# Identity products on TensorE in the normalisations and the path mixing of an eight-layer network

**Trace summary.** How to read it: one execution, slowest core, us unless ns; L and a number is a source line. 1 busy time by engine, 2 the same in 40 slices (tenths; PEclk the granted TensorE clock), 3 DMA queues, 4 the chain that set the end, 5 groups by cost and what they waited for, 6 DMA issues and landing times. The chain is left out here.

```text
span 1584.0 us, 49016 instructions
## 1 busy us (share of the span) xinstructions
PE 1242.6 (78%) x19683; PEld 779.9 (49%) x19683; DVE 1066.0 (67%) x3488; ACT 786.1 (50%) x1377; POOL 383.4 (24%) x624
## 2 busy tenths in 40 slices
PE   4599999655999996999347999996496797559993
PEld 2044444440444444789221444454356784346993
DVE  5688887576788875335677888854464466665685
ACT  4156666651566666436422666666464355252233
POOL 2211111132111111535352111101114004015343
PEclk9599999865999998899675999997788697569996
DMA  3322221424222212021222222204222000031313
GB/s 94 120 78 78 80 80 40 126 62 126 78 79 81 81 39 117 29 82 37 85 96 89 82 83 83 80 13 32 19 108 55 3 0 2 1 135 39 92 33 90
DMA packets 81369, 108.08 MB, mean 68 GB/s; under 512 B 28922, under 2 KB 63418, under 8 KB 80032
## 3 DMA queue, kind: packets, MB, share of 16 engines
q1 hardware_dynamic: 59179, 62.02, 12.5%
q0 software_dynamic: 17744, 40.81, 9.3%
q10 hardware_dynamic: 4261, 2.72, 0.6%
HBM read 82.78 MB, written 24.71 MB: 68 GB/s over the span
## 5 line engine op out<-in xcount | busy, mean ns | idle before, releaser
L850 DVE CUSTOM_DVE_ANT_0 biased_scores<-scores_ps,bias_strip 128x512 f32<-128x512 f32 x768 | 498.6, 688 | 128.1 <-PE scores_ps L732 103.4
L823 ACT ACTIVATE probs_t<-scores_t_ps 128x1024 f32<-128x1024 f32 x384 | 392.8, 1023 | 173.4 <-PE scores_t_ps L784 173.1
L732 PE MATMUL scores_ps<-k_split,q_split 48*128 48x512 bf16 x768 | 282.7, 417 | 70.0 <-DMA q_split<-q_scr 55.1
L740 PE MATMUL scores_t_ps<-q_split,k_split 51*128 51x512 bf16 x768 | 252.0, 396 | 0.0
L803 PE MATMUL out_t_ps<-probs_t,v_head 128*32 128x128 f32 x6144 | 242.9, 274 | 0.1
L784 PE MATMUL scores_t_ps<-bias_rows,flip 96*32 96x512 bf16 (+14 forms) x3072 | 221.1, 360 | 0.0
L803 PEld LDWEIGHTS out_t_ps<-probs_t,v_head 128*32 128x32 f32 x6144 | 177.5, 110 | 49.7 <-issue 1.5
L732 PEld LDWEIGHTS scores_ps<-k_split,q_split 48*128 48x128 bf16 x768 | 67.3, 94 | 239.2 <-DVE neg_max L850 110.2
L261 POOL TENSOR_TENSOR x_res<-x_res,y_sub 128x512 f32<-128x512 f32 x32 | 40.9, 1277 | 248.8 <-ACT y_sub L236 248.8
L1035 POOL DMA_DIRECT2D bias_rows<-bias_parts_scr x48 | 33.3, 694 | 275.9 <-PE scores_t_ps L784 275.9
L784 PEld LDWEIGHTS scores_t_ps<-bias_rows,flip 96*32 96x32 bf16 x3072 | 46.6, 94 | 105.9 <-issue 105.9
(11 more groups left out here) (340 smaller groups left out, 2184.4 us busy)
## 6 DMA issues: line engine op xcount, KB each, us to landing
bias_strip<-bias_scr POOLq DMA_DIRECT2D x48, 448.0 KB, 3.8
bias_rows<-bias_parts_scr POOLq DMA_DIRECT2D x48, 186.0 KB, 5.0
slots<-in_slot_fill SPq DMA_DIRECT2D x2, 2405.0 KB, 15.2
q_split<-q_scr SPq DMA_DIRECT2D x93, 48.0 KB
k_split<-k_scr SPq DMA_DIRECT2D x90, 48.0 KB
q_scr<-parts SPq DMA_DIRECT2D x12, 256.0 KB, 2.1
k_scr<-parts SPq DMA_DIRECT2D x12, 256.0 KB, 2.5
paths<-in_fir SPq DMA_DIRECT2D x3, 1024.0 KB, 7.0
```

What stands on the lines that cost most here:

```text
L732: pe.matmul(s_ps[:, w, :], qs[u][rows, y * P:(y + 1) * P], ks[u][rows, y // TB * S:(y // TB + 1) * S], start=True, stop=True).then_inc(sco ...
L740: pe.matmul(st_ps[:, 2 * (g % 2) + w, :], ks[u][rows, y * P:(y + 1) * P], qs[u][rows, y // TB * S:(y // TB + 1) * S], start=True, stop=Fal ...
L823: ac.activation(probs[:, j % 2, kt, :, :], st_ps[:, 2 * (g % 2):2 * (g % 2) + 2, :], ACT.Exp, scale=-1.0).then_inc(probs_made.sem, 1)
L850: ve.tensor_tensor_reduce(out=biased[:, w, :], in0=s_ps[:, w, :], in1=reversed_row(strip[u], last), scale=1.0, scalar=3e38, op0=ALU.add, o ...
```

**Old kernel.**

- time, median of 3 runs: 1590.35 us (1590.19 to 1594.0)
- time of the profiled execution: 1585.84 us
- its span in the profile: 1584.0 us
- TensorE, matrix products busy: 1242.6 us (78%)
- VectorE busy: 1066.0 us (67%)
- ScalarE busy: 786.1 us (50%)
- GpSimd busy: 383.4 us (24%)
- mean granted clock of TensorE: 0.862

**Reference program.**

```python
x = L0_attn_x
x = x + _layernorm(_L0_attn_ref(_layernorm(x, axis=-1), ...), axis=-1)
x = x + _layernorm(_L0_ffn_ref(_layernorm(x, axis=-1), ...), axis=-1)
...
x = x + _layernorm(_L3_attn_ref(_layernorm(x, axis=-1), ...), axis=-1)
x = x + _layernorm(_L3_ffn_ref(_layernorm(x, axis=-1), ...), axis=-1)

# in _L3_attn_ref: the path mixing
paths = (short, longp, delta, v)
gate_in = jnp.concatenate([hidden_states] + [stats(p) for p in paths], -1)
hmid = jax.nn.gelu(gate_in @ gate_w1.T + gate_b1, approximate=False)
logits = hmid @ gate_w2.T + base_bias.reshape(-1)
...
probs = jax.nn.softmax(logits, -1)
...
out = sum((probs[..., i, None] * p for i, p in enumerate(paths)))
out = out * jax.lax.rsqrt(jnp.mean(out * out, -1, keepdims=True) + 1e-05) * onorm_w
```

**Modification.** A helper `warm` repeats products of the identity with the identity, 512 columns wide, into a part of PSUM that is written over later or has been read. In every normalisation with transposes four of them are placed after the first statistics of round 1, and one or two by each group of transposes. In the path mixing the first four products of the hidden layer wait for two of the four statistics of the first half, the transposes of the second half's statistics stand ahead of its four products, the exponentials of the first half ahead of the copies of the second half's statistics, and four identity products stand at the end of TensorE's program.

```diff
--- before.py
+++ after.py
@@ -38,6 +38,7 @@
 HALF = B * S // 2
 BT = REV - W
 EPS = 1e-5
+WARM = 4
 
 
 class Signal:
@@ -111,6 +112,12 @@
             signal = self.signals.pop(name)
             signal.close(n)
             self.spare.append(signal)
+
+
+def warm(net, pe, bank, n):
+
+    for _ in range(n):
+        pe.matmul(bank, net.ident[:, :], net.ident[:, :].unsqueeze(1).broadcast_to([P, TB, P]), start=True, stop=True)
 
 
 def start(net):
@@ -266,7 +273,15 @@
         if pre:
             @block.tensor
             def _(pe):
+                turned, spare = (xt_ps[:, g, :].rearrange("p (t c) -> p t c", t=TB) for g in (0, B - 1))
+                pe.wait_ge(stats_ready[1].sem, stats_ready[1].at(1))
+                warm(net, pe, spare, WARM)
                 for g in range(B):
+                    if 0 < g < B - 1:
+                        warm(net, pe, spare, 1 if logits else 2)
+                    elif g == B - 1 and not logits:
+                        pe.wait_ge(turned_act.sem, turned_act.at(1))
+                        warm(net, pe, turned, 2)
                     pe.wait_ge(normed[1].sem, normed[1].at(g + 1))
                     pe.wait_ge(normed_rest.sem, normed_rest.at(g + 1))
                     for t in range(TB):
@@ -280,6 +295,8 @@
                 if logits:
                     pe.wait_ge(turned_dve.sem, turned_dve.at(1))
                     logits(pe, B - 1)
+                else:
+                    warm(net, pe, turned, 2)
                 if line:
                     line.tensor(pe)
 
@@ -2636,15 +2653,22 @@
             pe.wait_ge(gate_in.sem, gate_in.at(16 * N_IN))
             for half in range(HALVES):
                 g = 2 * half
-                for i in range(4 * half, 4 * half + 4):
-                    hidden_x(i)
+                if half == 0:
+                    pe.wait_ge(reduced.sem, reduced.at(2))
+                    for i in range(4):
+                        hidden_x(i)
                 pe.wait_ge(reduced.sem, reduced.at((half + 1) * NP))
                 turn_stats(g)
                 turn_stats(g + 1)
+                if half:
+                    for i in range(4, 8):
+                        hidden_x(i)
                 for i in range(4 * half, 4 * half + 4):
                     hidden_stats(i)
                 logits(g)
                 logits(g + 1).then_inc(gate_logits_ready.sem, 1)
+            pe.wait_ge(rms_summed.sem, rms_summed.at(1))
+            warm(net, pe, path_ps[:, 0, :].rearrange("p (t c) -> p t c", t=TB), WARM)
 
         @block.scalar
         def _(ac):
@@ -2692,9 +2716,9 @@
                 gelu(i)
             square(1, 2)
             square(1, 3)
+            exponentials(0)
             copy_stats(2)
             copy_stats(3)
-            exponentials(0)
             for i in range(4, 8):
                 gelu(i)
             exponentials(1)
```

**Predicted.** The prediction took TensorE's idling in normalisations with transposes, which drops its clock to 1.2 GHz, and VectorE's path-mixing wait as the costs. Plus 1.4 and minus 6.5 gave -5 us, 1585 us; range 1573 to 1597.

**After the run.** The kernel needs nearly the same time, 0.31% more.

The change makes the kernel slower: 1595.57 us against 1590.19 us, both medians of nine runs. The ratio is 1.0031, with a 95% interval of 1.0017 to 1.0046.

What follows compares the result with a forecast made beforehand.

Steps and rivals of the forecast that it cites:

- the normalisations and the stages behind them together: Eight normalisations with their next stages: added products cost time, faster clock returns some; together plus 1.4 us.
- the term of the path mixing: Path mixing: earlier exponentials and first products moved next to the others, together minus 6.5 us.
- the strongest one to the other side: Seven later normalisations delayed 3 us more than the clock returns: plus 21 against minus 6.5, 1605 us; slower given 0.18.
- the next stage's start: Second normalisation: with the added products, the next stage was estimated to start 3 to 4 us later.
- the return: Stage after the second normalisation: half speed costs about 3 us, of which 1.5 could be won.
- the net: Second normalisation and its next stage together: plus 2 us.
- The lateness of the first group: Second normalisation: four opening products from 305.94 end about 6 us later, at 312 instead of 309.47.
- nearly fill the spacing of the groups: Second normalisation: two identity products by each group, 1.9 us, nearly fill the time between groups.
- The other four of that kind: Four other normalisations, whose next stage runs longer at half speed: plus 0.6 us each.
- The first normalisation: First normalisation: no cost or gain, since its clock is high.
- The two with router products: Two normalisations with router products, which get fewer added products: minus 1.5 us each.
- The wait for the exponentials: Path mixing: VectorE's 7.52 us wait shrinks by about 5.5 us; second half's logits give perhaps 2 back.

**Why the prediction was wrong.**

**The main cause.** The kernel became slower because the identity products beside each group of transposes lie on the path of the normalisation. With these products taken out and all the rest of the change kept, the kernel took 1571.75 us against 1587.74 before (ratio 0.9900, 0.9884 to 0.9917). With them it took 1595.57 (ratio 1.0031). With these products as the only change it took 1604.67 against 1590.88 (ratio 1.0094, 1.0069 to 1.0119).

**The step that failed.** The prediction reckoned the normalisations and the stages behind them together at plus 1.4 us. With the normalisations changed alone the kernel took 1602.04 us against 1590.88, so this term was about plus 11 us. In the trace of that run the eight normalisations were 20.0 us longer and the whole span 14.7, so only some 5 us came back in other stages. The sum of minus 5 us, 1585 us, had the wrong sign because of it; the term of the path mixing, minus 6.5 us, was nearly right. The measured 1595.57 us lies inside the stated range of 1573 to 1597 us, near its upper end, but the direction was wrong. The prediction had named this very way as the strongest one to the other side, the delay of the normalisations exceeding what the clock returns, and priced it at 1605 us.

**Where the term was mis-sized, in the second normalisation** (the one before the quantised layer). The prediction put the next stage's start 3 to 4 us later, the return at 1.5 us, and the net at 2. The stage became 5.1 us longer (18.21 to 23.34 us) and the return was 1.5 us (the next stage went from 6.36 to 4.87), net 3.6. The lateness of the first group, forecast at 2.5 us, was 3.0 us: the first transposes began 13.63 us after the start of the stage instead of 10.62. That was not the mistake. The mistake was to find that two products, 1.9 us, "nearly fill the spacing of the groups", to read this as harmless, and to leave the transposes out of that reckoning. Before, the groups were turned every 1.7 us or so on the average (from the first transposes at 309.47 us to the last ones at 314.49), and with two products and the transposes TensorE needs 2.15 us for each. From the first transposes to the last it took 7.1 us instead of 5.0, and these 2.1 us came on top of the 3.0. An engine that needs longer per group than the groups take to come adds its excess at each, and it can never make up a late start. With the opening four products alone the first group was 2.2 us late, the last 0.6, and the stage took 18.46 us.

**The other four of that kind** were put at plus 0.6 us each, stage and follower together, by granting each a larger return. Their normalisations became 3.4 to 4.2 us longer. The returns are smaller than that and cannot all be told from scatter. The inputs of the delta layer took 39.4 to 39.8 us in the traces with products by the groups and 41.0 to 43.1 in those without. Where projections of the attention follow, the stages were 0.6 and 1.2 us shorter in the trace of the whole change, about as much as they differ between traces of unchanged code (0.5 and 1.1 us). The dense layer returned nothing. There the first products did become faster (7.1 us instead of 8.6), but its output adds to a table that a transfer fills, and this transfer starts with the stage and took 29.7 us from issue to landing (29.0 before). The waits of the dense layer after the change, longest first (who waits, for what, total, times, longest):

```profile
DVE y_sub L1315 <- DMA y_sub<-in_ffn_b_down: 31.5, 1, 31.5
...
PE down_ps L1248 <- DVE y_sub L1315: 9.9, 1, 9.9
```

VectorE waits 31.5 us for the transfer of the table (29.8 before), and TensorE's wait behind it grew from 7.7 to 9.9 us. Faster products only wait longer there.

**The first normalisation** was counted as nothing, because its windows show a granted clock of 1.00. It became 4.8 us longer. A window of the kernel before (start and end, length, busy time of TensorE, its weight loads, VectorE, ScalarE and GpSimd, then granted clock, DMA share, GB/s) and TensorE's transposes there (start, length in us; in brackets, the idle time before and what ended it):

```profile
8.00:12.00 4.00, 0.63 (x3) 0.64 (x4) 3.83 (x25) 2.36 (x5) 0.59 (x1) 1.00 0.31 86
```

```profile
11.37 1.11 PE L273 MATMUL xt_ps_a<-ident,y_sub 128*128 128x128 f32 x4 [11.37 <-ACT y_sub L236]
13.46 1.11 PE L273 MATMUL xt_ps_a<-ident,y_sub 128*128 128x128 f32 x4 [0.97 <-ACT y_sub L236]
```

Four transposes take 1.11 us here, as long as at the granted 0.50 in the second normalisation, and 0.60 us at full speed after the change. So this stretch ran at 1.2 GHz. The 1.00 stands ahead of the first change of the clock in the record, which goes up to 1.00 at 26.7 us; durations should have been read instead. And nothing came back: TensorE waits 4.81 us between this normalisation and the next stage, before and after, and that stage's first products took 3.75 us after the change against 3.41. The Trainium skill, "TensorE: Matmul & The Clock Gate", Part 1, warns that the clock events of a trace are not to be trusted singly; this trace agrees, by the 1.11 us beside the 1.00.

**The two with router products** were put at minus 1.5 us each. They became 2.1 and 0.8 us shorter in the trace of the whole change (0.6 and 1.8 with the normalisations changed alone, so the split is scatter). They have one product by the middle groups only and none at the end, and their last work is 16 records of router products, which took 2.00 us instead of 3.42 in the first of the two. With the opening products alone they were 2.2 us shorter each, so beside those the single ones gained nothing; without the opening products they were 1.7 and 1.9 us shorter.

**The path mixing** was put at minus 6.5 us. Changed alone it gave 1582.59 us against 1590.88 (ratio 0.9951, 0.9935 to 0.9967), and in the traces of the whole change the stage went from 68.1 to 61.9 us and the projection behind from 9.3 to 8.5. The split into parts was less good. The wait for the exponentials shrank by 7.1 us rather than 5.5, and moved alone they made the stage 3.0 us shorter, since the second half's logits then end last. The kernel's time with that move alone cannot be told from before (0.9981 to 1.0002). How the rest divides between the moved products and the four closing products was not tried apart. But the closing four are again on the path. With the path mixing changed alone, VectorE's last instruction ended at 1384.41 us and the closing products at 1386.18; the next stage began behind the latter (start, length in us; L120 are the identity products, ao_t_ps is of the next stage):

```profile
1379.69 6.49 PE L120 MATMUL path_ps<-ident 128*128 128x512 f32 x8 [14.04 <-DVE prob_sums L2789]
...
1383.18 1.23 DVE L2796 TENSOR_TENSOR q_tok<-mixed,inv_rms 128x1024 f32<-128x1024 f32 x1
...
1386.48 1.94 PE L955 MATMUL ao_t_ps<-ident,q_tok 128*128 128x128 f32 x16 [0.30 <-PEq L2567]
```

They held that stage up by 1.8 us there (0.5 in the trace of the whole change), and the projection behind became 0.8 us shorter.

**Why nothing can pass.** The Trainium skill, "TensorE: Matmul & The Clock Gate", Part 3 under "The mechanism", says that products start and end in program order. The trace agrees: transposes whose data was ready began at the end of the identity products ahead of them each time (in the second normalisation at 316.92 us, behind products that began at 310.44 and took 6.64 us). A product without a use is therefore not idle filling once the next useful product is ready.

**What to carry to other kernels.**

Work that only keeps an engine's clock up is free just where the engine would wait longer than the work lasts; compare its length at the speed it will run at with the gap that the trace shows, for every repetition. One late start ahead of a series is nearly absorbed if the engine is faster than the series' supply (here 2.2 us became 0.25 at the end of the stage), while the same work at every step makes the engine the slowest of the chain. Check too what the next stage waits for: a higher clock returns nothing where a transfer ends last.

**What was not expected of the hardware.**

The clock did not stay up by itself once it had been raised. In the second normalisation, with the opening four products alone, the transposes ran at full speed (0.60 us for four), TensorE then waited between groups (0.53 and 0.59 us) and 1.57 us ahead of the next stage, and the granted clock was 1.00 until 317 us and 0.53 in the 3 us after it; the products of the quantised layer, which begin there, took 5.30 us, as before the change. With two products by each group they took 3.81. So the products by the groups do what they are there for, at 5 us for 1.5. The granted clock of the profile reads 1.00 ahead of the first recorded change although the transposes there show half speed (1.11 us for four, 0.60 at full speed).
